# Attention and gated cell: last head's output product in fp32, gates reordered and filler products in the tail

### What does this kernel compute?

```python
def xattn(x, context, Wq, Wk, Wv, Wo, bo):        # H = 8 heads, D = 64
    q = (x @ Wq).reshape(B, Nq, H, D)             # x: 1 x 1024 x 128
    k = (context @ Wk).reshape(B, Nkv, H, D)      # context: 1 x 6404 x 96
    v = (context @ Wv).reshape(B, Nkv, H, D)
    attn = softmax(einsum('bihd,bjhd->bhij', q, k) * D ** -0.5)
    return einsum('bhij,bjhd->bihd', attn, v).reshape(B, Nq, H * D) @ Wo + bo

def cell(x, wf, uf, bf, wi, ui, bi, wc, uc, bc, wo, uo, bo, in_c):   # one step
    ft = sigmoid(x @ wf.T + in_c @ uf.T + bf)
    it = sigmoid(x @ wi.T + in_c @ ui.T + bi)
    gt = tanh(x @ wc.T + in_c @ uc.T + bc)
    c = ft * in_c + it * gt
    return tanh(x @ wo.T + c @ uo.T + bo)

x = x + xattn(layernorm(x), ctx_768, ...)
x = x + cell(layernorm(x), ...)
```

### Which lines change?

The last head's turned heads are copied once, in fp32, into `oT_last`, and multiplied with an fp32 copy of the last head's part of `Wo` (loaded twice, for the two halves of the partitions) as two products over 64 rows each, written to two banks and added by one addition over both. The first half's third gate on ScalarE stands ahead of these copies, and a small activation loads the table of functions before the first gate. TensorE's order changes: the output products stand ahead of the first half's output-gate products, the first half's hidden rows ahead of the second half's gates, and in these all high-part products of three gates ahead of their low-part products. In five places 25 products in all (`keep_busy`) write to a bank that nobody reads.

```diff
@@ -205,6 +205,9 @@
         uoT = sb("uoT", [P, P], F32)
         o_norm = sb("o_norm", [P, QT, DH], F32)
         oT = sb("oT", [P, QG], BF16)
+        Wo_last = sb("Wo_last", [P, DM], F32)
+        oT_last = sb("oT_last", [P, PART], F32)
+        table = sb("table", [P, 1], F32)
         yT = sb("yT", [P, NQ], F32)
         part_max = sb("part_max", [P, QT, PIECES], F32)
         neg_max = sb("neg_max", [P, QT], BF16)
@@ -259,8 +262,8 @@
         acc4 = acc[:, 0:QT * (DH + 1)].rearrange("p (n c) -> p n c", n=QT)
         spare_bank = scb[3]
         heads_bank = [bank, scb[1]]
-        y_bank = [acc, bank]
-        rows_bank = [scb[2], scb[3]]
+        y_bank = [accs, sc[1]]
+        rows_bank = [mxb[0], scb[2]]
         turned_bank = [scb[1], bank]
         gates_bank = [[acc, scb[2], mxb[0], scb[1]], [scb[3], mxb[1], acc, bank]]
         hrows_bank = [mxb[0], scb[2]]
@@ -274,6 +277,7 @@
         load_ctx = [sem(f"load_ctx{n}") for n in range(GROUPS)]
         load_wo = sem("load_wo")
         load_late = sem("load_late")
+        load_last = sem("load_last")
         load_bias = sem("load_bias")
         stored = sem("stored")
         ident_ready = sem("ident_ready")
@@ -319,8 +323,7 @@
         res_done = sem("res_done")
         last_div = sem("last_div")
         last_turned = sem("last_turned")
-        last_high = sem("last_high")
-        last_low = sem("last_low")
+        last_kept = sem("last_kept")
         last_y = sem("last_y")
         last_added = sem("last_added")
         last_rows = sem("last_rows")
@@ -387,6 +390,10 @@
             sp.dma_start(cbc, in_c.rearrange("(a d) -> a d", a=1).broadcast_to([P, P])).then_inc(load_g, 16)
             sp.dma_start(cols[:, 3:4], fbo.rearrange("(p a) -> p a", a=1)).then_inc(load_bias, 16)
             sp.dma_start(cols[:, 4:5], xbo.rearrange("(p a) -> p a", a=1)).then_inc(load_bias, 16)
+
+            for a in range(2):
+                sp.dma_start(Wo_last[a * DH:(a + 1) * DH, :],
+                             Wo[(HEADS - 1) * DH:HEADS * DH, :]).then_inc(load_last, 16)
 
             sp.wait_ge(bank_free, USE["K", HEADS - 1, CHUNKS - 1] + 1)
             sp.dma_start(x_late, x[0].rearrange("(n p) d -> p n d", p=P)).then_inc(load_late, 16)
@@ -910,12 +917,12 @@
                              ident[:, :]).then_inc(last_turned, 1)
 
             def last_output(p):
-                head = HEADS - 1
-                pe.wait_ge(last_low, p + 1)
-                y = y_bank[p][:, 0:PART]
-                pe.matmul(y, Wo_hi[:, ds(head * DM, DM)], oT[:, queries_in(p)], start=True, stop=False)
-                pe.matmul(y, Wo_lo[:, ds(head * DM, DM)], oT[:, queries_in(p)], start=False,
-                          stop=True).then_inc(last_y, 1)
+                pe.wait_ge(last_kept, p + 1)
+                q = slice(p * P, (p + 1) * P)
+                for a in range(2):
+                    m = pe.matmul(y_bank[p][:, a, 0:P], Wo_last[half_rows(a), :], oT_last[half_rows(a), q], start=True,
+                                  stop=True, skip_group_check=True)
+                m.then_inc(last_y, 1)
 
             def last_output_rows(p):
                 pe.wait_ge(last_added, p + 1)
@@ -929,10 +936,15 @@
                     m = pe.transpose(turned_bank[p][:, k * P:(k + 1) * P], xc[:, n, :], ident[:, :])
                 m.then_inc(last_xT, 1)
 
-            def last_gate_products(p, w):
+            def last_high_products(p, w):
+
                 b, q = gates_bank[p][w][:, 0:PART], queries_in(p)
                 pe.matmul(b, gateT_hi[:, w, :], xn2_hi[1][:, q], start=True, stop=False)
                 pe.matmul(b, gateT_lo[:, w, :], xn2_hi[1][:, q], start=False, stop=False)
+
+            def last_low_products(p, w):
+
+                b, q = gates_bank[p][w][:, 0:PART], queries_in(p)
                 return pe.matmul(b, gateT_hi[:, w, :], xn2_lo[1][:, q], start=False, stop=w < 3)
 
             def last_gate_o_state(p):
@@ -946,6 +958,11 @@
                     c = p * PART + k * P
                     m = pe.transpose(hrows_bank[p][:, k * P:(k + 1) * P], hT[1][:, c:c + P], ident[:, :])
                 m.then_inc(last_hrows, 1)
+
+            def keep_busy(b, n):
+
+                for _ in range(n):
+                    pe.matmul(b, identb[:, :], gateT_hi[:, 0:2, :].rearrange("p w k -> p (w k)"), start=True, stop=True, skip_group_check=True)
 
             pe.wait_ge(xn2_kept, 2)
             gate(0, 0, mxb[0])
@@ -956,30 +973,40 @@
             p_times_v(N_STEPS - 1)
             pe.wait_ge(p_ready, N_STEPS)
             pe.wait_ge(bank_free, USE["Y", GROUPS_OF_QUERIES - 2] + 1)
+            keep_busy(scb[3][:, 0:PART], 6)
             last_heads(0)
             last_heads(1)
+            keep_busy(scb[3][:, 0:PART], 3)
+            pe.wait_ge(load_last, 32)
+            last_output(0)
+            last_output(1)
             pe.wait_ge(gate_done, 2)
             times_normalised(0, 3, mxb[1], False)
-            last_output(0)
-            last_output(1)
             last_output_rows(0)
             last_output_rows(1)
             pe.wait_ge(cell_step, 3)
             pe.matmul(mxb[1], uoT[:, :], cT[0], start=False, stop=True).then_inc(o_ready, 1)
-            last_normalised_turned(0)
-            last_normalised_turned(1)
-            for p in range(2):
-                pe.wait_ge(last_xlo, p + 1)
-                if p == 1:
-                    pe.wait_ge(h_done, 1)
-                    pe.wait_ge(last_gated, 1)
-                for w in range(3):
-                    last_gate_products(p, w).then_inc(last_gate, 1)
-                last_gate_products(p, 3)
+            keep_busy(scb[3][:, 0:PART], 6)
             pe.wait_ge(gate_done, 3)
+            pe.wait_ge(h_done, 1)
             for k in range(QT):
                 m = pe.transpose(scb[0][:, k * P:(k + 1) * P], hT[0][:, k * P:(k + 1) * P], ident[:, :])
             m.then_inc(h_rows, 1)
+            keep_busy(scb[3][:, 0:PART], 6)
+            last_normalised_turned(0)
+            keep_busy(scb[3][:, 0:PART], 4)
+            last_normalised_turned(1)
+            for p in range(2):
+                pe.wait_ge(last_xhi, p + 1)
+                if p == 1:
+                    pe.wait_ge(last_gated, 1)
+                for w in range(3):
+                    last_high_products(p, w)
+                pe.wait_ge(last_xlo, p + 1)
+                for w in range(3):
+                    last_low_products(p, w).then_inc(last_gate, 1)
+                last_high_products(p, 3)
+                last_low_products(p, 3)
             last_gate_o_state(0)
             last_gate_o_state(1)
             last_hidden_rows(0)
@@ -1176,10 +1203,9 @@
             minus_max_rows(0)
             for block_n in range(N_BLOCKS):
                 run(block_n)
-            def last_heads_high(p):
+            def last_heads_kept(p):
                 act.wait_ge(last_turned, p + 1)
-                act.copy(oT4[0:DH, p, 0, :], heads_bank[p][0:DH, 0:P])
-                act.copy(oT4[0:DH, p, 1, :], heads_bank[p][DH:P, 0:P]).then_inc(last_high, 1)
+                act.copy(oT_last[:, p * P:(p + 1) * P], heads_bank[p][:, 0:P]).then_inc(last_kept, 1)
 
             def last_normalised(p):
                 act.wait_ge(last_xT, p + 1)
@@ -1198,11 +1224,12 @@
                                bias=cols[:, 3:4]).then_inc(last_h, 1)
 
             act.wait_ge(gate_step, 2)
+            act.activation(table[:, :], gate_bias[:, 0:1], ACT.Sigmoid)
             gate(0, 0, mxb[0])
             gate(0, 1, mxb[1][:, :])
-            last_heads_high(0)
-            last_heads_high(1)
             gate(0, 2, scb[0])
+            last_heads_kept(0)
+            last_heads_kept(1)
             hidden(0, mxb[1][:, :])
             act.wait_ge(pv_done, N_STEPS)
             last_normalised(0)
@@ -1497,17 +1524,10 @@
                                       rden[:, two].rearrange("p (n a) -> p n a", a=1).broadcast_to([P, 2, DH]),
                                       ALU.mult).then_inc(last_div, 1)
 
-            def last_heads_low(p):
-                dve.wait_ge(last_high, p + 1)
-                for a in range(2):
-                    m = dve.tensor_tensor(oT4[DH:P, p, a, :], heads_bank[p][a * DH:(a + 1) * DH, 0:P],
-                                          oT4[0:DH, p, a, :], ALU.subtract)
-                m.then_inc(last_low, 1)
-
             def last_add_output(p):
-                y = yT[:, QG + p * PART:QG + (p + 1) * PART]
+                y = yT[:, QG + p * PART:QG + (p + 1) * PART].rearrange("p (a q) -> p a q", a=2)
                 dve.wait_ge(last_y, p + 1)
-                dve.tensor_tensor(y, y_bank[p][:, 0:PART], y, ALU.add).then_inc(last_added, 1)
+                dve.tensor_tensor(y, y_bank[p][:, :, 0:P], y, ALU.add).then_inc(last_added, 1)
 
             def last_residual(p):
 
@@ -1554,8 +1574,6 @@
             for block_n in range(N_BLOCKS):
                 run(block_n)
             last_divide()
-            last_heads_low(0)
```

(1 more changed line is left out.)

### What did one profiled run look like?

How to read it: one execution, slowest core, us unless ns; L and a number is a source line. 1 busy time by engine, 2 the same in 40 slices (tenths; PEclk the granted TensorE clock), 3 DMA queues, 4 the chain that set the end, 5 groups by cost and what they waited for, 6 DMA issues and landing times.

```text
span 908.4 us, 31485 instructions
## 1 busy us (share of the span) xinstructions
PE 878.2 (97%) x14407; PEld 535.0 (59%) x14439; DVE 606.7 (67%) x652; ACT 707.8 (78%) x804; POOL 821.0 (90%) x465
## 2 busy tenths in 40 slices
PE   6998999999999999999999999999999999999986
PEld 4334565666566665666566665666566666666654
DVE  5887667676766667676766667676766667675434
ACT  6988878787887878787887878787787878787874
POOL 6899988999899988999899988999899988999793
PEclk9999999999999999999999999999999999999999
DMA  8000000000000000000000000000000000000000
GB/s 212 1 1 2 3 2 3 2 2 2 3 2 2 3 3 2 2 3 2 3 2 2 2 3 3 3 2 3 2 3 2 3 2 3 25 3 2 2 2 24
DMA packets 8204, 7.86 MB, mean 9 GB/s; under 512 B 1480, under 2 KB 7112, under 8 KB 8072
## 3 DMA queue, kind: packets, MB, share of 16 engines
q1 hardware_dynamic: 7624, 4.87, 2.2%
q10 hardware_dynamic: 448, 0.98, 0.4%
HBM read 5.33 MB, written 0.52 MB: 6 GB/s over the span
## 4 chain that ended last, share of the span: by engine, by line
PE 72%; POOL 16%; DVE 6%; ACT 3%; issue 2%; DMA 1%; ACTq 0%; POOLq 0%
PE sc L742 21%; POOL prob_lo L497 15%; PE accs L787 10%; PE mx L588 9%; PE accs L789 8%; PE accs L792 8%; PE sc L770 4%; DVE part_max L1315 4%; PE accs L572 2%; ACT prob L1112 2%; PE accs L576 1%; PE accs L574 1%; POOL V L450 1%; DVE o_norm L1417 1%; DMA V<-in_ctx_dram 1%
## 5 line engine op out<-in xcount | busy, mean ns | idle before, releaser
L497 POOL TENSOR_TENSOR prob_lo<-prob 128x1024 bf16<-128x1024 f32 (+1 forms) x411 | 754.1, 1865 | 59.5 <-ACT prob L1112 57.2
L1315 DVE TENSOR_REDUCE part_max<-mx 128x1 f32<-128x1024 f32 x368 | 450.0, 1223 | 221.7 <-PE mx L588 221.2
L1112 ACT ACTIVATE prob<-sc 128x1024 f32<-128x1024 f32 (+1 forms) x416 | 396.8, 1006 | 132.5 <-PE sc L770 132.4
L787 PE MATMUL accs<-V,prob 128*128 128x65 bf16 x3264 | 306.0, 193 | 7.3 <-POOL prob_lo L497 5.2
L789 PE MATMUL accs<-V,prob 128*128 128x64 bf16 x3264 | 304.2, 194 | 0.0
L787 PEld LDWEIGHTS accs<-V,prob 128*128 128x128 bf16 x3264 | 228.1, 98 | 62.5 <-issue 34.0
L742 PE MATMUL sc<-q_hi,K 64*128 64x512 bf16 (+1 forms) x1664 | 244.4, 372 | 0.9 <-DVE part_max L1315 0.9
L789 PEld LDWEIGHTS accs<-V,prob 128*128 128x128 bf16 x3264 | 232.2, 97 | 0.2
L792 PE MATMUL accs<-V,prob_lo 128*128 128x65 bf16 x3264 | 231.2, 193 | 0.0
L1130 ACT CAST sc<-shift 128x1024 f32<-128x1024 bf16 (+1 forms) x187 | 183.3, 980 | 5.9
L742 PE MATMUL sc<-q_lo,K 64*128 64x512 bf16 (+1 forms) x832 | 156.1, 372 | 0.0
(11 more groups left out here) (242 smaller groups left out, 510.2 us busy)
## 6 DMA issues: line engine op xcount, KB each, us to landing
V<-in_ctx_dram SPq DMA_DIRECT2D x3, 384.0 KB, 8.0
V<-in_ctx_dram ACTq DMA_DIRECT2D x2, 384.0 KB, 6.3
V<-in_x_dram SPq DMA_DIRECT2D x2, 256.0 KB, 8.1
K<-in_L_xattn_Wo_dram SPq DMA_DIRECT2D x2, 256.0 KB, 9.2
ctx_lo<-in_x_dram SPq DMA_DIRECT2D x1, 512.0 KB, 4.5
V<-in_ctx_dram SPq DMA_DIRECT2D x3, 96.0 KB, 2.7
V<-in_L_xattn_Wq_dram SPq DMA_DIRECT2D x1, 256.0 KB, 7.4
out_dram<-xnT_lo SPq DMA_DIRECT2D x1, 256.0 KB, 2.4
```

The costliest lines, as they stand in the source:

```text
L497: pool.tensor_tensor(prob_lo[:, s, :], prob[:, s, :], prob_hi[:, s, :], ALU.subtract).then_inc(lo_pool, 1)
L787: pe.matmul(acc4[:, qt, :], hi, V[:, off:off + DH + 1], start=t == 0 and qt == 0, stop=False, skip_group_check=True)
L1112: act.activation(p, sc[step % 2][:, :, 0:score_columns(step)], ACT.Exp, scale=SCALE).then_inc(p_ready, 1)
L1315: return dve.tensor_reduce(part_max[:, qts[0], piece:piece + 1], b[:, :, :], AX.XY, ALU.max)
```

### What were the times without the change?

| | us |
|---|---|
| time, median of 3 (all: 908.12, 909.81, 910.05) | 909.81 |
| the profiled execution's own time, and its span | 910.18, 908.4 |
| TensorE busy (share of the span) | 878.2 (97%) |
| ScalarE, VectorE, GpSimd busy | 707.8, 606.7, 821.0 |
| end of the last product of probabilities and V | 889.77 |
| start of the last head's output product, part 0 | 892.00 |
| start of the last of the gates on ScalarE (part 1, gate 2) | 902.45 |
| start of VectorE's last addition ahead of the last store | 905.70 |

### Faster or slower?

New time over old: 0.9978, so close to no change.

The changed kernel takes 908.09 us (median of 14 runs, 907.24 to 908.71), the kernel before beside it 909.51 us (14 runs, 908.12 to 911.34). The ratio is 0.9978, with a 95% interval of 0.9971 to 0.9986: faster by 0.22%, about 2.0 us of 909.5, while the two medians lie 1.42 us apart. A second set of runs gave 0.9979 (0.9970 to 0.9989).

What follows compares the result with a forecast made beforehand. The prediction took the tail behind the last probability products, a chain of short steps, as the bound. Gains of 0.8 + 0.3 + 0.85 = 1.95 us from 909.81 gave 907.9 us, 8 in 10 between 906.7 and 909.0.

Steps and rivals of the forecast that it cites:

- the fall of the clock: Old kernel's tail: TensorE, little busy at 894 us, runs at half clock from 898; with 25 fillers 2.4 GHz was expected.
- The output product: Last head's output product: one copy releases the fp32 product, rows turned at about 892.3 us instead of 893.09; 0.8 us gained.
- The early third gate: First half's gate 2 at about 889.5 us: GpSimd's product ends by about 892.8, freeing VectorE's small operation; 0.3 us gained.
- The gates: Second half's gates: fillers keep TensorE at full clock and high products start ahead of low parts; 0.85 us gained.
- the full clock on the first twelve products: Second half's gates on TensorE: each of these products takes 0.11 us instead of 0.21; 1.2 us of TensorE.
- the high products ahead of the low: Second half's gates on TensorE: high products start ahead of the low parts, counted as a help without its own size.
- The 0.4 taken off for ScalarE: Second half's gates: ScalarE's three gates and the wait for the first of them give back 0.4 of 1.2 us.
- The fillers' own cost: TensorE's waits in the tail: fillers, 0.65 us for six, fit almost exactly and cost 0.1 us at most.
- The strongest counter-case: Tail on TensorE: fillers don't hold the clock, run at half and delay the turns; about 910.5 us, slower given 0.05.

### Why was the prediction right in its sum, and one term wrong?

**Main cause.** Most of the gain is TensorE's clock, held through the second half's gates by products that nobody reads. Take as the tail the time from VectorE's reciprocal, its first step behind the last product of probabilities and V, to its last addition. With 25 such products alone put into the old kernel the tail is 1.31 us shorter (14.60 us instead of 15.91, ratio 0.9989); with the whole change but without them it is 0.50 us shorter (15.41). Together that is 1.81, and the full change measured 1.78 (14.13). Each tail is read from one execution; two executions of the changed kernel gave 14.13 and 14.14 us. By times alone the full change (0.9971 to 0.9986) and the one without these products (0.9981 to 1.0000) are not told apart. More executions stand behind the clock: its mean over the span is 1.000 in all eleven with those products alone in the old kernel, and in 4 of 33 of the old kernel as it was.

**The total.** 907.9 us was forecast, in a range of 906.7 to 909.0, from a gain of 1.95 us; the tail became 1.78 us shorter and the time is 908.09 us, ratio 0.9978 (0.9971 to 0.9986). The chance was split between "faster by over 0.2%" (0.52) and "within 0.2%" (0.43), since the gain was expected at that bound; it came out there, and as the interval takes in 0.998, on which side is not told. That the sum came so near is in part luck: in the term of the gates 0.4 us was taken off that is not lost, and an order was counted as a help that costs 0.50. The forecast also took the fall of the clock as certain. In the old kernel's executions it is not: those with a mean granted clock of 0.996, 0.998 and 1.000 have mean spans of 908.74, 907.83 and 906.38 us (14, 15 and 4 of 33). So what the change gains on average hangs on how often the clock falls in the old kernel.

**The output product**, one fp32 copy in place of copies and subtractions of high and low parts, was put at 0.8 us, and is 0.70: the addition behind the turn into rows moved from 3.77 to 3.07 us behind the reciprocal for part 0, the first 256 queries of the second half. The mechanism was that of the forecast. The product of part 0 starts 0.42 us behind the first copy's start, where copies and subtractions made it 1.21, and then the rows wait for the first half's output-gate products, which were moved behind the output product; this wait gives back 0.3 of 1.0 (with the split product put back in the new order the tail is 15.12 us, 0.99 more).

**The early third gate** of the first half was put at 0.3 us through VectorE's small operation, which adds a constant to the variances (128x2): 0.49 to 0.17 us, 0.32. In the old kernel that operation ended 0.03 us after GpSimd's last operation for the first half's cell, an addition, did (895.31 and 895.28). With fillers alone in the old kernel the two ends are 894.79 and 894.76, and with ScalarE's old order in the changed one 893.95 and 893.92, the small operation taking 0.50 and 0.37 us; it took 0.17 in every trace where GpSimd was done. The Trainium skill, "GPSIMD Engine Reference", section "Specifications", says that GpSimd's interfaces to the on-chip memory are shared with VectorE, with contention for VectorE's instructions in a two-port mode or with two inputs from that memory; the held operation reads and writes that memory, and the trace agrees with a contention there, though no run shows which of the two conditions it meets. Not every VectorE operation on that memory is held: the two statistics operations (L1520) took 0.48 us beside GpSimd's addition and 0.49 without it. But the forecast saw only half of what the gate is worth in the new order: with ScalarE's old order put back, the early load of the function table taken out with it, the tail is 15.27 us, 1.14 more. In the new order the product with the first half's cell and the first half's hidden rows stand ahead of the second half's turns on TensorE, and they come 1.66 us later. By the trace 0.95 of this come with the late table load. And about 1.1 us at the last of the turns are an estimate of what the ten fillers between the hidden rows and that turn cost, when they have no wait left to fill.

**The gates** of the second half were put at 0.85 us and are 0.76. Here the size was near and one term was wrong. The forecast took 1.2 us for the full clock on the first twelve products, counted the high products ahead of the low as a help without a size, and took off 0.4 for ScalarE's three gates and the wait for the first of them. From the turn of part 1 (the last 256 queries, the turn ahead of the gates) to VectorE's product of two gates for the cell of part 1 it is 4.82 us in the old kernel and 3.56 with fillers alone: the clock is worth 1.26 us. The first twelve products bring it: from the start of the first to that of the thirteenth it is 2.56 us in the old kernel (898.62 to 901.18) and 1.32 with fillers alone (898.10 to 899.42), as forecast. The 0.4 taken off for ScalarE is the term that failed: ScalarE gives nothing back. What does give back is the high-parts-first order, and it costs 0.50 us: with each low product behind its own high products the full change has 3.56 us there, too, instead of 4.06, and a tail of 13.64 us instead of 14.14. At half clock the changed kernel without fillers needs 0.47 us more for this stretch than the old one (5.29 us against 4.82). It costs because the low part is hardly late (in the changed kernel the low part of part 0 is there at 896.60 us, as the turn of part 1, which TensorE does first, ends) while ScalarE, the next in the chain, gets its first gate after seven products and not three; and in part 1 the six high products come behind the wait for part 0's first gate, so ScalarE idles for 0.38 us.

The sum that the traces bear out is 0.70 + 0.32 + 1.26 - 0.50 = 1.78 us. The last two are the difference of 4.82 and 4.06 taken apart through the 3.56 that two other kernels measured.

**The clock.** In the old kernel's trace the granted clock is 0.50 (1.2 GHz) between 898 and 900 us, after TensorE was busy for 0.66 us of the two from 894 and for 0.90 of the two from 896; in the traces with fillers it is 1.00 (2.4 GHz) through the gates. The Trainium skill, "TensorE: Matmul & The Clock Gate", section "What's actually happening", tells that a gate passes half or all of the array's clock pulses by how busy the engine has been; by that rule products without a reader should do as well as others, and the traces agree: 25 of them, 0.11 us each, held it.

**The fillers' own cost** was put at 0.1 us at most. It is nil: the turn of part 0 starts 6.40 us behind the reciprocal with them and 6.45 without. They fit only as long as the first half's cell is on time; with ScalarE's old order put back, twelve of them stand in front of a turn whose data had been ready for 1.3 us.

**The strongest counter-case**, a clock that falls in spite of the fillers, to 910.5 us, did not come about.

### What carries over to other kernels?

Where a tail of short dependent steps leaves TensorE idle again and again ahead of its last dense stretch, look at the granted clock of that stretch, and at the mean clock of many executions, as the fall may come in some and not in others. If it is at half, products that nobody reads, placed between the real ones, can hold the clock: here 25 of them shortened the tail by 1.31 us. Keep each group a bit shorter than the wait that it fills; they cost nothing only as long as they fit. When several gates feed another engine, finish the first one's products first: pulling products of the others ahead can only pay if the late operand is late by more than they take. Here that order cost 0.50 us. And when an engine's order is changed, count from the trace what now stands ahead of the critical step, fillers too: an early result on another engine can turn from a side matter into a condition (here 1.14 us of tail).

### What did the runs show of the hardware?

- In the trace with the fillers taken out of the change the clock fell although TensorE had no idle gap over 0.87 us ahead of the gates (0.87, 0.75 and 0.50 us, with 1.13 and 0.81 us busy in the two windows of 2 us); it did not fall in the trace with the fillers in and ScalarE's old order, which has one gap of 1.48 us and is busy on both sides of it (1.84 us of the two from 890, 1.79 of the two from 894). The longest single gap does not tell.
- The same kernel does not always fall: with no fillers in the changed kernel three of eleven executions kept a mean granted clock of 1.000 (mean span 905.97 us) and seven had 0.998 (907.56).
- After the reciprocal, the copy of the turned heads starts 0.99 and 1.00 us later in the two kernels without fillers ahead of the turn, and 0.92 or 0.93 in the six with six fillers there: with fillers running up to it, the next real product and the copy behind it were through 0.07 us sooner.
- A VectorE operation of 128x2 on the on-chip memory took 0.37 to 0.50 us beside a GpSimd addition of 128x512, ending 0.03 us behind it in all three traces that have this, and 0.17 us otherwise.
- Two products of 64 rows in fp32, over the two halves of the partitions (128 columns each), take 0.49 us together, from the first one's start to the last one's end; the addition behind them starts 0.54 us after the first.
